# Loading experts 1 to 7 at the start of the expert layer instead of during the self attention before it

## The diff under test

The block of the self attention issues the gate and expert 0 alone. The expert layer's block begins on SyncE with the transfers of experts 1 to 7, ahead of the masks, the context and experts 8 to 15. The ring, the semaphores and every computation stay as they are.

```diff
@@ -1848,8 +1848,7 @@
 
     def load_early(self, e):
         e.dma_start(self.wg[:], chunked(self.w["wg"])).then_inc(self.sem("gate_loaded"), 16)
-        for x_ in range(self.RING):
-            self.load_expert(e, x_)
+        self.load_expert(e, 0)
 
 
 def token_choice_experts(nc, st, m, early):
@@ -1878,6 +1877,8 @@
 
         @block.sync
         def _(e):
+            for x_ in range(1, RING):
+                m.load_expert(e, x_)
             for x_ in range(RING, E):
                 if x_ == RING:
                     early.load_second(e)
```

## The program it belongs to

```python
def _L0_ffn_ref(x, Wg, bg, w1, b1, w2, b2, w3, b3):
    K = 64
    logits = jnp.einsum('bsd,de->bse', x, Wg) + bg      # 16 experts
    probs = jax.nn.softmax(logits, axis=-2)             # over the 128 tokens
    vals, idx = jax.lax.top_k(jnp.transpose(probs, (0, 2, 1)), K)
    tok = x[bidx, idx]                                  # 64 tokens of each expert
    h = jax.nn.relu(jnp.einsum('bekd,edo->beko', tok, w1) + b1b)
    h = jax.nn.relu(jnp.einsum('bekd,edo->beko', h, w2) + b2b)
    h = jnp.einsum('bekd,edo->beko', h, w3) + b3b
    return zeros.at[bidx, idx].add(h * vals[..., None])

x = x + _L0_attn_ref(_layernorm(x), ...)
x = x + _L0_ffn_ref(_layernorm(x), ...)
```

## Where the time went without the edit

| what | value |
|---|---|
| time, median of 3 executions | 2290.26 us (2290.24 to 2294.68) |
| profiled execution | 2287.75 us, span 2285.9 us |
| TensorE busy, share of the span | 2205.3 us, 96% |
| VectorE, ScalarE, GpSimd busy | 1608.5, 1478.4, 442.1 us |
| granted TensorE clock, mean | 0.99 |
| granted clock at 470 to 475, 475 to 480, 480 to 485, 485 to 490, 490 to 495 us | 1.00, 0.87, 0.50, 0.61, 1.00 |
| moved by DMA in the same five stretches | 303, 338, 351, 355, 233 GB/s |
| the eight matmuls of four fillers after the key products, from 486.98 us | 1.91 us |
| gate bias, from issue on ScalarE's queue (485.00 us) to landing | 5.1 us |

### One profiled run, no edit

The page is one execution under the profiler, slowest core; times in us unless marked ns, Lnnn a source line. Parts: engine busy times, 40 slices in busy tenths (PEclk is TensorE's granted clock), DMA queues, the critical chain, the costliest instruction groups (busy, mean ns, idle before and its releaser), DMA issues. The chain is left out here.

```text
span 2285.9 us, 75438 instructions
## 1 busy us (share of the span) xinstructions
PE 2205.3 (96%) x30289; PEld 1917.3 (84%) x30289; DVE 1608.5 (70%) x3693; ACT 1478.4 (65%) x3181; POOL 442.1 (19%) x496
## 2 busy tenths in 40 slices
PE   8999999979999999999899999999989999999989
PEld 7888888878787878787787888888878888888878
DVE  5887777635777777777665778777746778777732
ACT  3777767635787878787653567777743767777621
POOL 3222212020212121211001222122123122222000
PEclk9999999999999999999999999999998999999999
DMA  7777777375353535352432877777616777777462
GB/s 146 130 130 129 133 133 119 67 224 150 103 133 96 133 96 133 96 133 67 133 96 81 142 125 127 131 131 117 108 55 144 126 133 127 125 128 130 67 241 83
DMA packets 152487, 280.07 MB, mean 123 GB/s; under 512 B 32829, under 2 KB 72078, under 8 KB 152218
## 3 DMA queue, kind: packets, MB, share of 16 engines
q1 hardware_dynamic: 148986, 272.52, 57.9%
q10 hardware_dynamic: 3232, 3.69, 0.5%
HBM read 120.94 MB, written 0.33 MB: 53 GB/s over the span
## 5 line engine op out<-in xcount | busy, mean ns | idle before, releaser
L654 DVE CUSTOM_DVE_ANT_0 L1x_p_s<-L1x_p_s,L1x_mask,L1x_neg_max 128x512 f32<-128x512 f32 (+1 forms) x400 | 289.1, 743 | 57.9 <-PE L1x_p_s L427 55.6
L1532 DVE TENSOR_REDUCE L0x_tops<-L0x_m_bank 128x1 f32<-128x448 f32 x448 | 263.0, 619 | 82.8 <-PE L0x_m_bank L1259 80.4
L1532 DVE TENSOR_REDUCE L3x_tops<-L3x_m_bank 128x1 f32<-128x448 f32 x448 | 263.3, 619 | 81.3 <-PE L3x_m_bank L1259 78.8
L556 ACT ACTIVATE L1x_prob<-L1x_p_s,L1x_neg_max 128x512 f32<-128x512 f32 (+1 forms) x400 | 274.8, 687 | 68.8 <-DVE L1x_neg_max L654 66.9
L1532 DVE TENSOR_REDUCE L2x_tops<-L2x_m_bank 128x1 f32<-128x448 f32 x448 | 263.1, 619 | 78.4 <-PE L2x_m_bank L1259 75.9
L1430 ACT ACTIVATE L3x_prob<-L3x_s_bank 128x512 f32<-128x512 f32 x448 | 220.5, 548 | 89.5 <-PE L3x_s_bank L1272 83.6
L1430 ACT ACTIVATE L0x_prob<-L0x_s_bank 128x512 f32<-128x512 f32 x448 | 220.5, 548 | 87.1 <-PE L0x_s_bank L1272 81.2
L1430 ACT ACTIVATE L2x_prob<-L2x_s_bank 128x512 f32<-128x512 f32 x448 | 220.5, 548 | 87.1 <-PE L2x_s_bank L1272 81.2
L436 PE MATMUL L1x_p_t<-net_ident,L1x_prob 128*128 128x128 f32 x1568 | 239.7, 274 | 14.9 <-ACT L1x_probT L311 12.6
L436 PEld LDWEIGHTS L1x_p_t<-net_ident,L1x_prob 128*128 128x128 f32 x1568 | 191.4, 140 | 57.2 <-ACT L1x_probT L311 23.8
L427 PE MATMUL L1x_p_s<-L1x_k_stack,L1x_q_stack 96*128 96x512 f32 (+1 forms) x400 | 180.9, 454 | 0.6 <-DMA L1x_k_stack<-L1x_kT 0.4
(11 more groups left out here) (876 smaller groups left out, 5850.8 us busy)
## 6 DMA issues: line engine op xcount, KB each, us to landing
L1x_k_stack<-L1x_kT SPq DMA_DIRECT2D x288, 128.0 KB, 2.4
net_ctx<-in_ctxT SPq DMA_DIRECT2D x39, 896.0 KB, 6.4
L0x_k_stack_odd<-L0x_kT_odd SPq DMA_DIRECT2D x168, 112.0 KB, 4.0
L2x_k_stack_odd<-L2x_kT_odd SPq DMA_DIRECT2D x168, 112.0 KB, 4.0
L3x_k_stack_even<-L3x_kT_even SPq DMA_DIRECT2D x168, 112.0 KB, 4.0
L3x_k_stack_odd<-L3x_kT_odd SPq DMA_DIRECT2D x168, 112.0 KB, 4.0
L0x_k_stack_even<-L0x_kT_even SPq DMA_DIRECT2D x165, 112.0 KB, 4.1
L2x_k_stack_even<-L2x_kT_even SPq DMA_DIRECT2D x165, 112.0 KB, 4.0
```

The costliest lines, as they stand in the source:

```text
L556: e.activation(prob[:, h % P_RING, 0:nk], p_s[h % S_RING][:, 0:nk], ACT.Exp, bias=neg_max[:, odd, h:h + 1], scale=-1.0).then_inc(sem("expe ...
L654: e.tensor_tensor_reduce(s, s, mask[:, odd, 0:nk], -1.0, neg_max[:, 1 - odd, h:h + 1], ALU.add, ALU.min, neg_max[:, odd, h:h + 1]).then_in ...
L1532: e.tensor_reduce(tops[:, b % 2, h, half:half + 1], m_bank[n % RING][:, 0:HALF], AX, ALU.max).then_inc(sem("m_free"), 1)
```

## Timing with the edit

About level: a run takes 0.42% less time than it did.

| what | before | after |
|---|---|---|
| time, median | 2286.26 us (2281.3 to 2294.68, 11 executions) | 2279.35 us (2269.77 to 2284.42, 11 executions) |
| ratio after to before, 95% interval | | 0.9958, 0.9942 to 0.9974 |
| profiled execution | 2287.75 us, span 2285.9 us | 2283.67 us, span 2281.9 us |

The ratio is a gain of 0.42%, or 9.6 us of 2286.26, with 5.9 to 13.3 us in the interval. It is that of the means of the eleven executions each, 2287.4 and 2277.8 us; the medians lie 6.9 us apart. The median of the kernel before was 2290.26 us over the three executions known to the forecast and 2286.26 us over eleven.

The account below looks back on a forecast made before the run. The barrier ending layer 0's self attention block, held by SyncE's expert transfers, was taken as the bound, not arithmetic. From 2290.26 us, 8.6 + 1.3 + 0.5 - 0.4 = 10.0 us saved gives 2280.3 us, range 2278.0 to 2283.5.

Parts of the forecast that it names:

- The main cause: End of layer 0's self attention block: every compute engine idles while SyncE hands over 24 expert transfers, 15.11 us; 8.6 us saved.
- the pace of a full queue: SyncE in layer 0's self attention block: its 24 expert transfers, 15.11 us from 468.58, go at a full queue's rate.
- The step that failed: End of layer 0's self attention: SyncE done near 471, so the vector operation ending at 475.05 us closes the block.
- 8.6 us from the barrier: Start of the expert layer: near 475.5 in place of 484.13 us, with about 0.45 us for the barrier; 8.6 us saved.
- 1.8 from the clock: TensorE entering the expert layer: no fall to half clock, saving 1.3 us in key products and 0.5 in the fillers.
- 0.4 lost to a bias: Expert layer's start: the gate's bias, issued on ScalarE's queue, may now hold the token choice by 0.4 us.
- Experts hidden, about 2 us of slack at expert 8: Expert layer: experts 1 to 7 land about 480 to 493; expert 8, the tightest, near 500, wanted near 502.
- The rival, a supply at half rate: Expert layer: other transfers halve the experts' rate, 4.5 us against 2.66, losing 13 us; slower by over 0.2%: chance 0.03.

## Afterwards

### Why the prediction was right in its cause and wrong in its sum

**The main cause was foreseen and is shown.** Before the change the block of layer 0's self attention ended when SyncE had issued 24 transfers of expert weights, 15.11 us, and every compute engine idled 9 us for it. With 21 of them moved to the next block, VectorE's wait fell from 9.08 to 0.30 us. With 32 transfers of 1 KB put in their place, which moved 2 GB/s, the wait was 9.31 us again and the median 12.5 us higher than the changed kernel's. So issue time on the one engine that the barrier waited for was the cost, not bandwidth. The forecast called the 15.11 us the pace of a full queue, and that reading doesn't hold: the 1 KB transfers took 0.50 us each with the DMA engines 0.15 busy, and the 24 expert transfers 0.63 us each, so most of that price was there without a full queue.

**The step that failed.** The forecast said that the vector operation that ends the attention, 12.2 us into the block, now closes it. So it put the attention's own length into the sum as fixed, and what could change in it at nothing. That was one profile's value. In two profiles of the changed kernel the attention took 12.41 and 14.33 us, so up to 2.1 us of the saving were given back; over all fourteen profiles of this work it took 12.2 to 14.5 us. A second term was put at nothing as well, the supply of the experts: in one of those two profiles late experts made the expert layer 1.3 us longer.

The rows show where the length comes from. TensorE idles near 2 us until the last of the attention's own seven transfers lands. That landing wandered: in the eleven profiles in which all seven are waited for, the first projection began 5.6 to 7.2 us into the block. And in some executions the granted clock then falls (0.75 in the stretch of the projections) and the first two projections take 2.05 and 1.81 us in place of 1.13 and 1.06. This happens in the kernel before as well, where a profile had an attention of 14.18 us. There it was nearly free, because SyncE ended last anyway: the time from the attention's first filler to the next cross attention's was 75.16 us with the fast attention and 75.73 with the slow one. The change put the attention's length on the path.

**The total.** The forecast was 2280.3 us (2278.0 to 2283.5) from 2290.26, a fall of 10.0 us. The median came out at 2279.35 us. The ratio of 0.9958 is a fall of 9.6 us of 2286.26, with 5.9 to 13.3 in the interval; the medians fell by 6.9 us, since the kernel before, taken as 2290.26 us from three executions, has a median of 2286.26 over eleven. From that start the same sum would have given 2276.3 us, 3.1 below what was measured. The starting point was off by 4 us, more than the half width of the range, and the kernel before run against itself drifted by 2.6 us. That the forecast time and the measured median lie 1 us apart is in good part luck.

**Term by term.** The forecast was 8.6 us from the barrier, 1.8 from the clock, 0.4 lost to a bias.

- *8.6 us for the barrier.* The gap itself gave 8.8 us (9.08 to 0.30); the barrier was put at 0.45 us and took 0.30.
- *1.8 us for the clock.* Right in kind and 0.3 us small, all of it in the fillers. The key products gave 1.3 us (2.90 to 1.62) as forecast, and the four fillers behind them 0.9 (1.91 to 1.05), not 0.5. With the idle time of the kernel before filled by dummy products, and the transfers left alone, the expert layer took 51.73 us in place of 53.84, 2.1 us less; with the change it took 51.66 us when nothing else disturbed it.
- *0.4 us lost as the gate's bias comes late.* It did not appear. The bias landed 3.1 us after its issue in place of 5.1, and nobody waited for it. The worry was sound where the queue stays full: with experts 1 to 3 kept in the attention's block the bias took 5.2 us, VectorE waited 1.5 us for it and TensorE 0.2 us for the choice of tokens.
- *Experts hidden, about 2 us of slack at expert 8.* The right place and too much slack. Expert 8, behind 1.5 MB of masks and context, was forecast 24.5 us after the expert layer's start and wanted at 26.5. In one profile of the changed kernel it was wanted at 26.0 and came at 26.8, which TensorE shows as a wait of 0.66 us, and expert 15 began 0.2 us late. In the repeated profile no expert was waited for. With the masks put behind expert 10 it was expert 11 that came 0.67 us late. Why the supply was 2 us slower than forecast is not separated.
- *The rival, a supply at half rate that loses 13 us and gives 2293 us.* Refuted: between 490 and 520 us the DMA engines moved 346 to 362 GB/s, and the loss was 1.3 us in one profile and nothing in the other.

Together, in one profile of each: 8.8 + 2.2 - 0.2 = 10.8 us in the undisturbed case, and 7.6 us when the projections fell to half clock and two experts came late. The forecast of 10.0 lies between, with a clock term that was too small and a bias term that did not come against two losses that it left out. The two profiles of the changed kernel average 9.5 us less than the two of the kernel before, (67.59 + 64.37) / 2 against (75.16 + 75.73) / 2, beside 9.6 by the ratio. With two profiles of each, 3.2 us apart after the change, so close a match is luck too.

**What stays open.** Why the clock falls in some executions during the attention and not in others: idle times of 1.98, 2.04 and 2.19 us ahead of the projections went with full clock and such of 1.98, 2.01 and 2.06 us with slow projections, so the idle time alone doesn't tell. With the first products waiting for two transfers in place of seven there was no idle time ahead of them and no slow projection, in three profiles. And filling the idle time of the kernel before lowered the median by 6.5 us, where the stretch that it touches shrank by 2.0. The unchanged kernel against itself strayed by 2.6 us, which does not cover the difference, and the mean granted clock of those executions was 0.9953 against 0.9915. So of the total of the change, too, a part may come from the clock in stages that no edit touches; the stretches don't show it.

### What to carry to other kernels

A prefetch is free only if its *issuing* is: a block that ends in a barrier over all engines can end with the engine that issues, so count the issues behind the block's own loads at their measured price (here 0.5 to 0.65 us for up to 256 KB), and leave in it no more than fit beside its compute (here twelve cost nothing, 24 cost 9 us). When such a floor is taken away, what had been hidden under it becomes the path, so take that part's length from several profiles before it goes into a sum. When totals wander by 0.1 to 0.2% with nothing changed, decide small questions by a fixed stretch of the trace between two landmarks.

### What the runs showed of the hardware

A VectorE operation was held by GpSimd. The scaling of a 128x128 tile in SBUF took 0.28 us in the profiles without the split wait (the attention's first products waiting for two transfers in place of seven), and 1.77, 2.12 and 2.60 us in the three with it, where it met a GpSimd memset of 128x2048 (1.80 us); each time it ended 0.08 us after the memset. In the two longest it had begun 0.24 and 0.72 us before the memset, while GpSimd was still in a TENSOR_TENSOR of 128x512, and it waited for both. In the kernel before, a scaling of 16x128 (line 1994) took 0.78 us while GpSimd added a mask (ending 0.08 us after it), and 0.28 us in the changed kernel, where GpSimd was idle then. This agrees with the Trainium skill, "SBUF — State Buffer", section "Who interferes with whom", which names such scalings among the operations that can take the port pair shared with GpSimd, an exclusive lock whose loser waits for the whole instruction. It is the likely reason why a lead of about 2 us in the projections was lost again; no run moved the memset to test it.

An issue on SyncE took 0.50 us for 1 KB (32 in 16.06 us), 0.50 us for 256 KB in a row of three (1.49 us) and 0.63 in a row of 24 (15.11 us), and 3.2 us for 1.75 MB (3 in 9.48 us).
